# Two samples' reciprocals by DMA broadcast and ScalarE copy, and gathers over 20 turns a chunk, in an attention-CIN tower

**Trace summary.** The page is one execution under the profiler, slowest core; times in us unless marked ns, Lnnn a source line. Parts: engine busy times, 40 slices in busy tenths (PEclk is TensorE's granted clock), DMA queues, the critical chain, the costliest instruction groups (busy, mean ns, idle before and its releaser), DMA issues.

```text
span 2964.9 us, 104003 instructions
## 1 busy us (share of the span) xinstructions
PE 2726.2 (92%) x43272; PEld 2169.7 (73%) x43272; DVE 1984.3 (67%) x1919; ACT 1593.7 (54%) x1977; POOL 2354.0 (79%) x1444
## 2 busy tenths in 40 slices
PE   0779898899899999999999999999999999999977
PEld 0667777777777777777777777777777877777745
DVE  1356676676667676677777777777777777777630
ACT  1445555555555555565555555555555565655511
POOL 6869888888889888888888888888888888888600
PEclk9899999999999999999999999999999999999979
DMA  3311111111112111121111111111111111111122
GB/s 87 90 44 29 31 27 29 50 26 27 33 31 63 47 44 40 41 67 43 44 45 44 48 42 47 45 43 46 45 47 46 43 45 44 48 43 46 49 69 89
DMA packets 162308, 138.37 MB, mean 47 GB/s; under 512 B 48218, under 2 KB 160794, under 8 KB 162235
## 3 DMA queue, kind: packets, MB, share of 16 engines
q1 hardware_dynamic: 157114, 134.72, 16.2%
q0 software_dynamic: 5120, 2.63, 0.6%
HBM read 89.46 MB, written 55.52 MB: 49 GB/s over the span
## 4 chain that ended last, share of the span: by engine, by line
PE 54%; POOL 27%; issue 8%; ACT 6%; SPq 2%; DMA 1%; DVE 1%; ACTq 0%; POOLq 0%; DVEq 0%
PE pO L812 13%; PE pF L787 12%; PE pSX L835 7%; PE pSX L768 7%; POOL x L403 6%; POOL pair L395 5%; PE pF L739 5%; POOL x L400 5%; POOL x L410 4%; POOL stage L344 4%; PE pR L823 3%; ACT ex L622 2%; PE pSX L840 2%; ACT x L644 1%; PE pO L800 1%
## 5 line engine op out<-in xcount | busy, mean ns | idle before, releaser
L622 ACT ACTIVATE ex<-pF 128x1600 f32<-128x1600 f32 x640 | 967.5, 1512 | 871.3 <-PE pF L787 871.1
L500 DVE TENSOR_TENSOR ex<-ex,pR 128x2000 f32<-128x2000 f32 x512 | 1122.4, 2234 | 188.4 <-PE pR L823 188.4
L787 PE MATMUL pF<-xphi,wphi 32*128 32x200 f32 x10240 | 702.3, 357 | 38.8 <-ACT ex L622 18.4
L812 PE MATMUL pO<-cw_sb,x0T 124*128 124x200 f32 (+1 forms) x3328 | 634.6, 342 | 1.3 <-ACT x0T L609 1.3
L787 PEld LDWEIGHTS pF<-xphi,wphi 32*128 32x128 f32 x10240 | 489.2, 186 | 166.7 <-issue 74.4
L410 POOL TENSOR_TENSOR x<-abc 128x1600 f32<-128x1600 f32 x128 | 368.6, 2880 | 301.8 <-PE pF L739 301.5
L812 PEld LDWEIGHTS pO<-cw_sb,x0T 124*128 124x128 f32 (+1 forms) x3328 | 556.2, 191 | 62.4 <-issue 60.3
L490 DVE RECIPROCAL rec<-pSX 128x200 f32<-128x200 f32 x128 | 180.2, 1408 | 536.4 <-PE pSX L768 536.4
L395 POOL TENSOR_TENSOR pair<-ex 128x1600 f32<-128x1600 f32 x128 | 460.5, 3597 | 29.0 <-ACT ex L622 29.0
L403 POOL TENSOR_TENSOR x<-x,abc 128x1600 f32<-128x1600 f32 x128 | 463.0, 3617 | 10.0
L835 PE MATMUL pSX<-ex,vsel 128*32 128x200 f32 x8192 | 442.2, 335 | 0.0
(11 more groups left out here) (86 smaller groups left out, 2408.8 us busy)
## 6 DMA issues: line engine op xcount, KB each, us to landing
c_rows<-c SPq DMA_DIRECT2D x256, 100.0 KB
u<-c_rows SPq DMA_DIRECT2D x128, 200.0 KB, 2.4
cwq<-cw_b SPq DMA_DIRECT2D x96, 195.3 KB
x_scratch<-xsum SPq DMA_DIRECT2D x128, 125.0 KB, 2.5
xq<-x_scratch SPq DMA_DIRECT2D x96, 125.0 KB
ex<-cw_b SPq DMA_DIRECT2D x32, 195.3 KB
e_rows<-ekf SPq DMA_DIRECT2D x8, 640.0 KB, 4.0
ea<-e_rows SPq DMA_DIRECT2D x128, 40.0 KB, 1.8
```

The source lines that it names most:

```text
L500: dve.tensor_tensor(ex[:, u, b, :, :], ex[:, u, b, :, :], pR[:, b % 2, 0:KH * G].unsqueeze(1).to_broadcast([P, Q, KH * G]), ALU.mult).then ...
L622: nc.scalar.activation(ex[:, u, :, r, :], pF[:, :, 0:KH * G], ACT.Exp).then_inc(s["exp_made"], 1)
L787: ins = pe.matmul(pF[:, b, h * G:(h + 1) * G], wphi[K * b:K * b + K, u, n:n + P], xphi[K * b:K * b + K, u, h * G:(h + 1) * G], start=True, ...
L812: ins = pe.matmul(pO[:, 0:G], x0T[0:n, ch, :], cw0_sb[0:n, ch, :], start=(ch == 0), stop=(ch == NCH - 1))
```

**Timings so far.**

| | before |
|---|---|
| median of three runs | 2956.62 us (2954.44 to 2968.44) |
| profiled execution, its own time | 2966.72 us |
| span of the profile | 2964.9 us |
| PE busy | 2726.2 us (92%) |
| POOL busy | 2354.0 us (79%) |
| DVE busy | 1984.3 us (67%) |
| ACT busy | 1593.7 us (54%) |
| one turn in the steady part (start of one quad's reciprocal, L490, to the next: 1614.05 to 1634.71) | 20.66 us |
| PE busy between 1500 and 2100 us, without gathers | 594.2 of 600 us |
| PE busy between 480 and 800 us, with gathers | 290.0 of 320 us |
| POOL busy between 480 and 800 us | 279.0 of 320 us |
| u<-c_rows, 200 KB, issue to landing (median) | 2.4 us |
| L634 rectifier into xphi, 128x400 | 0.62 us |

**Computes.**

```python
e = jnp.stack([tbl_0[ids[:, 0]], ..., tbl_39[ids[:, 39]]], axis=1)      # (512, 40, 32)
for wq, wk, wv, cw in params:                                         # two layers, 200 outputs each
    x0_wk = inputs * wk
    x0_wv = inputs * wv
    xi_wq = res * wq
    phi = jnp.einsum('bfk,bgk->bkfg', x0_wk, xi_wq)
    alpha = jax.nn.softmax(phi, axis=2)                               # over the 40 fields
    x = alpha * jnp.transpose(x0_wv, (0, 2, 1))[:, :, :, None]
    x = x.reshape(Bb, Kk, -1)
    out = jnp.einsum('bkc,cj->bjk', x, cw[0])
    outs.append(out)
    res = out
cat = jnp.concatenate(outs, axis=1)
z = cat.sum(axis=-1)
h = jnp.maximum(jnp.concatenate([z, dense_ctx], axis=1) @ W_top1 + b_top1, 0.0)
h = jnp.maximum(h @ W_top2 + b_top2, 0.0)
y = h @ W_top3
```

**Patch.**

`rec1` of samples 2 and 3 of a quad is stored to DRAM, loaded back twice with a broadcast over eight partition groups, and copied by ScalarE to `pR` after the third exponential of the turn; TensorE still spreads samples 0 and 1, and all four of the last quad. The SyncE queue's order within a turn is changed. Four embedding fields are gathered in two turns in place of five, two in each turn, so that a chunk takes 20 turns (2 to 22, 34 to 54, 66 to 86) in place of 16.

```diff
-FETCH = 5
+FETCH = 4
...
-LOOPS = [(2, 18, 1, None), (18, 34, 2, None), (34, 50, 3, 0), (50, 66, None, 0), (66, 98, None, 1),
-         (98, 124, None, 2)]
+LOOPS = [(2, 22, 1, None), (22, 34, None, None), (34, 54, 2, 0), (54, 66, None, 0), (66, 86, 3, 1),
+         (86, 98, None, 1), (98, 124, None, 2)]
...
+        r_rows = dram("r_rows", (2, K * G))
...
+        rec_bc = sb("rec_bc", [P, 2, KH * G])
...
+            def store_rec(t):
+                sp.wait_ge(s["rec_made"], t + 1)
+                sp.dma_start(r_rows.rearrange("b (k g) -> (b k) g", g=G), rec1[P // 2:P, :]
+                             ).then_inc(s["rec_stored"], 16)
+
+            def load_rec(t):
+                sp.wait_ge(s["rec_stored"], t * 16 + 16)
+                for j in range(2):
+                    src = r_rows[j].rearrange("(k x) -> k x", k=KL)
+                    sp.dma_start(rec_bc[:, j, :], src.unsqueeze(0).to_broadcast([F8, KL, KH * G])
+                                 ).then_inc(rec_loaded[j], 16)
...
             def turn(t, u, chunk=None):
+                step = chunk is not None and step_of(t + 1)
+                by_dma = live(t - 1) and not last_quad(t - 1)
+                if step:
+                    load_block(t + 1, chunk)
+                if by_dma:
+                    store_rec(t - 1)
+                if step:
+                    load_cw(t + 1, chunk)
+                if by_dma:
+                    load_rec(t - 1)
+                if live(t + 3):
+                    load_ea(t + 3)
+                if live(t + 2):
+                    store_c(t + 2)
                 if live(t + 5):
                     load_er(t + 5)
-                if live(t + 3):
-                    load_ea(t + 3)
-                if chunk is not None and step_of(t + 1):
-                    load_step(t + 1, chunk)
                 if live(t + 2):
-                    double_c(t + 2)
+                    load_u(t + 2)
                 if live(t - 1):
                     spill(t - 1)
...
-                for f in range(3) if u == 0 else range(3, FETCH):
+                for f in range(u * FETCH // 2, (u + 1) * FETCH // 2):
                     fetch(chunk, i * FETCH + f, stage[:, f, :], s["fetched"])
...
             def rec_1(t):
                 dve.wait_ge(s["sums_made"], t + 1)
                 if counts(t):
-                    dve.wait_ge(s["rec_spread"], t * 2)
+                    dve.wait_ge(s["rec_spread"], t)
+                    dve.wait_ge(s["rec_stored"], t * 16)
...
             def norm(t, u, b):
-                dve.wait_ge(s["rec_spread"], t * 2 + b // 2 + 1)
+                if b < 2:
+                    dve.wait_ge(s["rec_spread"], t + 1)
+                elif last_quad(t):
+                    dve.wait_ge(s["rec_spread"], QUADS + 1)
+                else:
+                    dve.wait_ge(s["rec_copied"], t * 2 + b - 1)
...
+            def copy_rec(t, j):
+                act.wait_ge(s["mult_made"], t * 4 + j + 1)
+                act.wait_ge(rec_loaded[j], t * 16 + 16)
+                nc.scalar.copy(pR[:, j, 0:KH * G], rec_bc[:, j, :]).then_inc(s["rec_copied"], 1)
...
                 for r in range(Q):
                     if live(t):
                         exp_1(t, u, r)
+                    if r == 2 and live(t - 1) and not last_quad(t - 1):
+                        copy_rec(t - 1, 0)
+                        copy_rec(t - 1, 1)
                     if r == 2 and live(t + 1):
                         split_c(t + 1, 1 - u)
...
-                if live(t - 1):
+                if last_quad(t - 1):
                     spread_rec(t - 1, 1)
```

More of the change, by code:

```diff
@@ L42, in live, with last_quad @@
     return not isinstance(t, int) or 0 <= t < QUADS
+def last_quad(t):
+    return isinstance(t, int) and t == QUADS - 1
 def step_of(t):
     return not isinstance(t, int) or 0 <= t - LAG < XB * (CHUNKS - 1)
-LOOPS = [(2, 18, 1, None), (18, 34, 2, None), (34, 50, 3, 0), (50, 66, None, 0), (66, 98, None, 1),
-         (98, 124, None, 2)]
+LOOPS = [(2, 22, 1, None), (22, 34, None, None), (34, 54, 2, 0), (54, 66, None, 0), (66, 86, 3, 1),
+         (86, 98, None, 1), (98, 124, None, 2)]
+FETCHED = {c: end for _, end, c, _ in LOOPS if c is not None}
 def run_turns(engine, turn, prepare, unrolled=False):
@@ L171, in cin_tower @@
             x0_turned x0T_kept out0_made out0_kept z0_made z0_kept c_made c_stored u_loaded xphi_made
-            phi_made exp_made pair_made sums_made rec_made rec_spread mult_made x_summed xsum_kept spilled
+            phi_made exp_made pair_made sums_made rec_made rec_spread rec_stored rec_copied mult_made x_summed xsum_kept spilled
             step_loaded step_turned step_kept step_made z1_added
@@ L177, in cin_tower @@
         gathered = [sem(f"gathered_{i}") for i in range(4)]
+        rec_loaded = [sem(f"rec_loaded_{j}") for j in range(2)]
         ring_loaded = [sem(f"ring_loaded_{r}") for r in range(RING)]
@@ L248, in load_ea, with store_c @@
                              ).then_inc(s["ea_loaded"], 16)
-            def double_c(t):
+            def store_rec(t):
[8 more added lines that the diff above has]
+                                 ).then_inc(rec_loaded[j], 16)
+            def store_c(t):
                 sp.wait_ge(s["c_made"], t + 1)
@@ L254, in double_c, with load_u @@
                                  ).then_inc(s["c_stored"], 16)
+            def load_u(t):
                 if counts(t):
@@ L263, in spill, with load_block @@
                 sp.dma_start(x_out[:, bass.ds(t * NB, NB), :], xsum[:]).then_inc(s["spilled"], 16)
-            def load_step(t, chunk):
+            def load_block(t, chunk):
                 q = t - LAG
@@ L271, in load_step, with load_cw @@
                     "o b x -> (o b) x")).then_inc(s["step_loaded"], 16)
+            def load_cw(t, chunk):
+                q = t - LAG
                 if counts(q):
@@ L297, in _ @@
             turn_cw1()
-            loop(1, 18, None)
+            loop(1, 22, None)
             store_rows(1)
-            loop(19, 32, None)
+            loop(23, 32, None)
             sp.wait_ge(s["spilled"], 16 * 32)
             sp.wait_ge(s["cw1_turned"], 16 * 14)
-            loop(33, 34, 0)
+            loop(33, 54, 0)
             store_rows(2)
-            loop(35, 50, 0)
+            loop(55, 64, 0)
+            sp.wait_ge(s["spilled"], 16 * 64)
+            loop(65, 86, 1)
             store_rows(3)
-            loop(51, 64, 0)
-            sp.wait_ge(s["spilled"], 16 * 64)
-            loop(65, 96, 1)
+            loop(87, 96, 1)
             sp.wait_ge(s["spilled"], 16 * 96)
@@ L904, in prepare @@
             def prepare(c):
-                pe.wait_ge(s["exp_made"], 5 * (18 + 16 * (c - 1)))
+                pe.wait_ge(s["exp_made"], 5 * FETCHED[c])
                 turn_e(c)
```

**Effect.** Faster: a run takes 1.7% less time than it did.

The changed kernel takes 2910.78 us, median of four runs (2909.92 to 2911.87), beside 2961.35 us for the kernel before on the same chips: ratio 0.9829, 95% interval 0.9801 to 0.9858. It is faster, by 50.6 us, less than half of the 106.6 us that the forecast of 2850 us promised, and outside its range.

What follows compares the result with a forecast made beforehand. TensorE was taken to bound the late steady turns and GpSimd those with gathers. Differences of -65, -26, +8 and -26 us over four stretches of turns, together about -109 us, gave 2850 us, range 2820 to 2895.

Steps and rivals of the forecast that it cites:

- dropping the second spread: Taking TensorE's 8 matmul records a turn that overlap the fourth scores away is worth some 0.65 us a turn.
- GpSimd limits the turns with gathers: While gathers run, GpSimd sets the pace: 23.54 us with three gathers, 21.07 us with two.
- the gathers would bring more than the broadcast: Most of the gain of about 109 us comes from the gathers' even spread, not from the broadcast.
- The DMA chain of the broadcast fits in 7.3 us: Between reciprocal and third exponential's end: store 2.5 to 3 us, loads 3 to 4 us, so they should just arrive.
- the sum: Differences over turns 2 to 34, 34 to 66, 66 to 86 and 86 to 126: -65, -26, +8, -26 us.
- The old side of the sum: Turns 2 to 34 of the kernel before, taken as 32 x 22.3 = 714 us.
- The new side: Turns 2 to 34 after the change: 20 x 21.07 + 12 x 19.0 = 649 us.
- Turns without gathers and without the contraction step: Twelve of turns 2 to 34 after the change, estimated at 19.0 us each.

**Why the forecast had the right sign and was twice too large.**

**The main cause of the measured outcome.** The gain of 50.6 us is that of evener gathers, and of a shorter TensorE turn, less what single turns lost where the reciprocals' DMA chain stood behind other work in SyncE's queue. The gathers alone gave 38.5 us, the broadcast alone 21.9 us. With the 14 copies of the large matrix issued one a turn, and the three row stores put behind the reciprocals' loads, the changed kernel took 2865.0 us, 45.8 us less: inside the range that was forecast (2820 to 2895) and 15 us from its centre. The queue is therefore the largest part of the 61 us that are missing between the forecast of 2850 us and the measured 2911, but not all that those 45.8 us suggest: the kernel before gained 18.6 us too when its copies were spread, which the forecast never counted, so that the landing near its centre is partly luck. Counted by turns in the profiles, the 128 turns shrank by 52 us where 109 were forecast. Of the 57 us between, the 14 copies took about 13 and the three turns behind row stores 18, together 31; the 60 turns with gathers, longer on average than forecast, took 20, and the twelve turns 22 to 33, which have neither gathers nor a step of the large contraction, took 9 (3 us go back, because the old turns were longer than summed).

The two halves alone gave 60 us, together 50.6. The likely reason, not tested by itself: the new schedule puts gathers into twelve more turns, and there GpSimd sets the pace, so that 0.65 us less of TensorE earns nothing.

**TensorE limits the late turns, and dropping the second spread takes 0.65 us from each: right.** A turn there fell from 20.66 to 20.0 us; scores and spread together had held TensorE for 1.55 us, the scores alone hold it for 0.89. Taking the 0.94 us that the spread's records show would have promised too much, because it overlapped the scores.

**GpSimd limits the turns with gathers, and two a turn take 21.07 us: right for a clean turn, too low as a mean.** A clean turn took 21.05 us, but the 60 turns with gathers averaged 21.4. The last turn of each stretch, where TensorE transposes the gathered rows and waits 2.68 us for ScalarE to copy them, took 23.8, 26.7 and 24.1 us. Turn 82 took 25.3 us, with a gap of 3.11 us ahead of a gather in place of 0.30; the kernel with the gathers rescheduled and no broadcast had that long turn as well (25.1 us). In the kernel before, turns with two and with three gathers averaged 22.4 us, its own long last turns included and the one behind the 14 copies left out. The forecast set this mean against the clean turn. A turn of 20.66 us without gathers leaves GpSimd room for nearly two, so moving the third into turns that had room costs 0.4 us there and saves up to 3 us where it was. That the gathers would bring more than the broadcast was right as well.

**The DMA chain of the broadcast fits in 7.3 us: right in most turns, with nothing to spare.** The store took 1.9 us from issue to landing (forecast 2.5 to 3); the loads were slower than forecast (3 to 4 us): where a copy waited for them, the first came 3.7 to 5.5 us after the loads' issue and the second 5.1 to 6.6 us. In a steady turn the third exponential ended at 2208.06 and the copies began then, without a wait; a copy takes 0.50 us (forecast 0.6). Of the 254 copies 28 waited for the loads, 53.6 us in all, and 27.1 of them are one wait in turn 1. In the turn next to that steady one the loads left 1.5 us later, counted from the reciprocal, the fourth exponential began 1.1 us later, and the turn took 20.31 us in place of 20.09. The Trainium skill, page "DMA: Bandwidth & Descriptors", section "Anatomy of one DMA", gives about 2 us of fixed cost for a DMA on GpSimd's path, most of it the receipt of the write; SyncE's store of 50 KB at 1.9 us agrees in size.

**The step that failed: the sum took the steady chain for every turn and did not follow the queue from end to end.** The store of the reciprocals waits for nothing but the reciprocal, so it was taken to leave at once. But SyncE's instructions run in order. At turn 1 it spent 27.5 us issuing the 14 copies that reorder the second layer's matrix, and at turns 23, 55 and 87 it stood waiting for the stores of a chunk's gathered rows. Before the change these blocks delayed only loads issued ahead of their use: the first cost about 15 us at turn 2, the row stores nothing that shows. The change put a chain with 7.3 us of room behind them. Spreading the copies gave 26.0 us in the changed kernel and 18.6 us in the old one, so about 7 us of the first block are the change's own (13 us, if only turns 1 and 2 of the profiles are compared); the row stores cost it 16.3 us. The Trainium skill, page "DMA: Bandwidth & Descriptors", section "Anatomy of one DMA", also says that "DMA engines do not wait on semaphores" and that the wait is made by the issuing sequencer before dispatch; the trace agrees: with the row stores and their wait in front, the reciprocals' store left 5.7 us after its data was ready (624.83 to 630.57), with both moved behind it 0.03 us after.

**The old side of the sum was undersized as well.** 32 turns at 22.3 us are 714 us; turns 2 to 33 took 731.2 us, with about 15 us of the block at turn 2 in them. The new side was undersized by as much: 649 us were forecast for the same turns and 668.4 measured. The difference came out at -62.8 us against -65, by luck and not because both sides were right; the block itself had only moved to turn 1, outside these turns.

**Turns without gathers and without the contraction step: 19.0 us forecast, 19.7 measured.** Over the twelve turns this makes 9 us. TensorE was busy 37.6 of 39.5 us in two of them (710.10 to 749.55), GpSimd 34.5, so TensorE is the fullest engine there too; that it sets these turns was not tested. What makes the gap of turn 82, and why turns 34 and 66, the first of two stretches of gathers, took 23.1 and 23.5 us, stays open.

**Did the DMA load slow all turns?** The traffic rose from 47 to 68 GB/s over the span, and the steady turn still fell by all of the 0.65 us. GpSimd also waited 259 us in total for er, whose load was moved behind the store of c. In the steady turn this cost nothing that shows: GpSimd waited 2.32 us for er, but before it had waited there 3 us for TensorE anyway. In the single long turns it was not isolated.

**What to carry to other kernels.**

When work moves from an engine to a DMA chain, write down the whole program of the issuing queue, the parts outside the loop first, and ask for each long run of issues and each wait in it what now stands behind. A chain with 7 us of slack cannot share a queue with a 27 us block, and even a load issued ahead of its use lost 15 us behind it. Set like against like in a sum: a mean that holds the long turns of the old kernel against a mean that holds those of the new one, not against its cleanest turn. And price an instruction that overlaps others by the distance of its neighbours' starts, not by its own duration.

**What the runs showed of the hardware.**

The same copies cost the issuing queue different times. The 14 copies in one run took 27.5 us of SyncE's time, about 2 us each (the first 0.64 us, the others 0.67 to 3.41); issued one a turn they took 0.62 to 0.71 us each. So spreading them did not only move the cost but cut it to a third. What holds the issue up in a dense run was not measured.
